# Low parts of the weights moved from VectorE to GpSimd, and the last pair's end computed with whole F32 weights

### What does this kernel compute?

```python
q = x + embed[stage][..., None]
x = x + softmax(q @ f.T) @ f                       # attention, 256 x 256
ctx = causal_ema(x, tau_ctx)
wg = sigmoid(concat([x, ctx]) @ Wg.T + bg)
gated = x * wg
mod = 0.5 + sigmoid(gelu(x @ Wn1.T + bn1) @ Wn2.T + bn2)        # 32 traces
traces = [causal_ema(gated * mod[..., d], tau[d]) for d in range(32)]
temporal = sum_d traces[d] * softmax(blend)[d]
gate = sigmoid(temporal @ Wtemp.T + btemp)
soma = gelu(x @ Wsoma.T + bsoma)
out = (soma * gate) @ Wout.T
x = x + layernorm(out) * gamma + beta
```

### What does the change do?

GpSimd makes all low parts of the weights, and VectorE none. ScalarE's high parts come later in its list. The third weight part (output and temporal weights) is loaded into a tensor of its own, `last_weights`, and stays there. For the last pair `temporal_rows` and `output_rows` multiply in F32 on these whole weights, one matmul in place of three, and the casts and subtractions that split the sum and the gated value are gone. The orders of the engines are new in the opening, in the second pair's stage (left out below) and in the last pair's.

```diff
@@ -162,7 +162,9 @@
...
         once = prod[:, :, :, :].rearrange("p i t n -> p (i t n)")
-        raw = [once[:, PARTS[0]:PARTS[1]], once[:, PARTS[1]:PARTS[2]], acc[:, 1].rearrange("p t n -> p (t n)")]
+        last_weights = sb("last_weights", [P, 2 * CT * D])
+        WoF, WtF = (last_weights[:, i * CT * D:(i + 1) * CT * D].rearrange("p (t n) -> p t n", n=D) for i in range(2))
+        raw = [once[:, PARTS[0]:PARTS[1]], once[:, PARTS[1]:PARTS[2]], last_weights[:, :]]
         rev = once[:, WC:WC + S + P]
...
@@ -350,6 +352,19 @@
...
+            def weights_low(i):
+                pool.wait_ge(w_high[i], 1)
+                at = slice(PARTS[i], PARTS[i + 1] if i else 2 * CT * D)
+                n = at.stop - at.start
+                if i == 0:
+                    hidden = raw[0][:, n:].rearrange("p (t n) -> p t n", n=P)[:, :, 0:P // 2]
+                    pool.tensor_tensor(Wn1[0][:, :, P // 2:], hidden, Wn1[0][:, :, 0:P // 2].bitcast(F32),
+                                       ALU.subtract).then_inc(c_wn1, 1)
+                pool.tensor_tensor(WL[:, at], raw[i][:, 0:n], WH[:, at].bitcast(F32), ALU.subtract).then_inc(w_low[i], 1)
+                if i == 0:
+                    pool.tensor_tensor(WL[:, WC:], both_x, WH[:, WC:].bitcast(F32), ALU.subtract).then_inc(c_wlow, 1)
...
@@ -439,9 +454,12 @@
...
             first.residual_beta()
+            weights_low(0)
             first.next_keys_low()
+            weights_low(1)
             second.next_queries()
             first.leaving()
+            weights_low(2)
             second.add(1)
...
@@ -457,9 +475,9 @@
...
             second.add(15)
-            second.next_keys_low()
             second.leaving()
             second.residual_beta()
+            second.next_keys_low()
...
@@ -656,12 +674,6 @@
...
-                def sum_high_rows(b):
-                    need(act, o_ps, (s - 1) * 2)
-                    need(act, sum_dv, (s - 1) * 2 + b + 1)
-                    act.copy(tailh[:, :, of(b)], acc[:, pa, :, of(b)]).then_inc(acch_sb, 1)
...
@@ -669,11 +681,6 @@
...
-                def gated_high_rows(b):
-                    need(act, sg_dv, (s - 1) * 2 + b + 1)
-                    act.copy(tailh[:, :, of(b)], attP[:, b].rearrange("p (e s) -> p e s", s=S)).then_inc(sgh_sb, 1)
...
@@ -798,20 +803,19 @@
...
             first.exps(1)
-            weights_high(1)
             first.prob_high(0)
...
             near_high(range(0, 4))
+            near_high(range(4, 8))
+            near_high(range(8, 12))
             weights_high(0)
-            near_high(range(4, 8))
             first.x2_high(0)
...
             first.x2_high(1)
+            first.next_keys_high()
             first.x2_whole(1)
-            near_high(range(8, 12))
+            first.context_high(0)
             second.exps(0)
-            first.context_high(0)
-            first.next_keys_high()
             second.exps(1)
...
@@ -820,12 +824,14 @@
...
             first.hidden_high()
+            first.context_put(1)
             near_high(range(12, 16))
-            first.context_put(1)
             first.mods_tanh()
             first.keep_mods()
+            weights_high(1)
             first.gate_tanh(0)
             first.gate_tanh(1)
+            weights_high(2)
             first.keep_turned_mods()
...
@@ -895,24 +900,20 @@
...
             last.sum_high(0)
-            last.soma_gelu(0)
             last.sum_high(1)
...
             last.keep_gated(1)
+            last.soma_gelu(0)
             last.temporal_tanh(0)
...
             last.squares(0)
-            final.sum_high_rows(0)
             last.squares(1)
-            final.sum_high_rows(1)
+            last.variance()
             final.tanh_rows(0)
-            final.gated_high_rows(0)
             final.tanh_rows(1)
-            last.variance()
-            final.gated_high_rows(1)
             final.squares_rows(0)
...
@@ -1065,21 +1066,21 @@
...
-                    need(pe, accl_dv, (s - 1) * 2 + b + 1)
+                    need(pe, sum_dv, (s - 1) * 2 + b + 1)
                     for e in range(CT):
                         for k in range(CT):
-                            ins = thrice(attP[:, b, e * S:(e + 1) * S], blocks(Wt, k, e),
-                                         (tailh[:, k, of(b)], taill[:, k, of(b)]), k == 0, k == CT - 1)
+                            ins = pe.matmul(attP[:, b, e * S:(e + 1) * S], WtF[:, k, e * P:(e + 1) * P],
+                                            acc[:, pa, k, of(b)], start=(k == 0), stop=(k == CT - 1))
                     ins.then_inc(tg_ps, 1)
...
-                    need(pe, sgl_dv, (s - 1) * 2 + b + 1)
+                    need(pe, sg_dv, (s - 1) * 2 + b + 1)
                     for t in range(ST):
...
                         for k in range(CT):
-                            ins = thrice(attP[:, b, t * D:(t + 1) * D], (tailh[:, k, at], taill[:, k, at]),
-                                         [w[:, k, :] for w in Wo], k == 0, k == CT - 1)
+                            ins = pe.matmul(attP[:, b, t * D:(t + 1) * D], prod[:, 0, k, at], WoF[:, k, :],
+                                            start=(k == 0), stop=(k == CT - 1))
                     ins.then_inc(o_ps, 1)
...
@@ -1234,11 +1235,11 @@
...
             first.scores(1)
-            turn_leave()
             spin(tailP[:, 1], 14)
             first.turn_prob(0)
+            first.turn_prob(1)
             turn_wrep()
-            first.turn_prob(1)
+            turn_leave()
             spin(tailP[:, 1], 10)
...
@@ -1374,23 +1375,23 @@
...
             last.near_unit(3)
+            last.near_unit(4)
             last.soma_sums(1)
-            last.near_unit(4)
+            last.near_unit(5)
             last.turn_gated(0)
-            last.near_unit(5)
+            last.near_unit(6)
             last.turn_gated(1)
-            last.near_unit(6)
             last.near_unit(7)
-            last.states(0, 0)
             last.near_unit(8)
             last.near_unit(9)
+            last.states(0, 0)
+            last.near_unit(10)
             last.states(0, 1)
-            last.near_unit(10)
             last.near_unit(11)
-            last.temporal(0)
+            last.states(1, 0)
             last.near_unit(12)
             last.near_unit(13)
-            last.states(1, 0)
+            last.temporal(0)
             last.near_unit(14)
...
@@ -1541,17 +1542,6 @@
...
-            def weights_low(i):
-                dve.wait_ge(w_high[i], 1)
-                if i == 0:
-                    dve.tensor_tensor(WL[:, WC:], both_x, WH[:, WC:].bitcast(F32), ALU.subtract).then_inc(c_wlow, 1)
-                at = slice(PARTS[i], PARTS[i + 1])
-                dve.tensor_tensor(WL[:, at], raw[i], WH[:, at].bitcast(F32), ALU.subtract).then_inc(w_low[i], 1)
-                if i == 0:
-                    dve.wait_ge(w_low[0], 1)
-                    dve.tensor_copy(Wn1[0][:, :, P // 2:], Wn1[1][:, :, P // 2:].bitcast(F32)).then_inc(c_wn1, 1)
...
@@ -1572,6 +1562,9 @@
...
                         need(dve, g_dv, s * 2 + u + 1)
+                    if u == CT and not z:
+                        dve.wait_ge(w_low[1], 1)
+                        dve.wait_ge(c_wlow, 1)
                     need(dve, near_ps, s * NU + u + 1)
...
@@ -1613,24 +1606,12 @@
...
-                def sum_low_rows(b):
-                    need(dve, acch_sb, (s - 1) * 2 + b + 1)
-                    dve.tensor_tensor(taill[:, :, of(b)], acc[:, pa, :, of(b)], tailh[:, :, of(b)].bitcast(F32),
-                                      ALU.subtract).then_inc(accl_dv, 1)
...
                     v = attP[:, b].rearrange("p (e s) -> p e s", s=S)
-                    dve.scalar_tensor_tensor(out=v, in0=v, scalar=1.0, in1=soma[:, pa, :, of(b)],
+                    dve.scalar_tensor_tensor(out=prod[:, 0, :, of(b)], in0=v, scalar=1.0, in1=soma[:, pa, :, of(b)],
                                              op0=ALU.add, op1=ALU.mult).then_inc(sg_dv, 1)
-                def gated_low_rows(b):
-                    need(dve, sgh_sb, (s - 1) * 2 + b + 1)
-                    dve.tensor_tensor(taill[:, :, of(b)], attP[:, b].rearrange("p (e s) -> p e s", s=S),
-                                      tailh[:, :, of(b)].bitcast(F32), ALU.subtract).then_inc(sgl_dv, 1)
...
@@ -1830,61 +1811,59 @@
...
             power_row()
-            even_rows()
+            reversed_row()
             first_queries(0)
-            reversed_row()
             first_queries(1)
...
             first.least(0)
-            halved_columns()
             keep_bias_rows()
...
             blend_weights()
-            gate_weights()
-            keep_leave()
+            mods_weights()
+            even_rows()
+            first.row_inverse()
             keep_wrep()
             first.prob_low(0)
-            first.row_inverse()
             first.prob_low(1)
+            gate_weights()
+            near_low(range(0, 4))
+            first.residual(0)
+            keep_leave()
```

(108 more changed lines are left out.)

### What did one profiled run look like?

The page is one execution under the profiler, slowest core; times in us unless marked ns, Lnnn a source line. Parts: engine busy times, 40 slices in busy tenths (PEclk is TensorE's granted clock), DMA queues, the critical chain, the costliest instruction groups (busy, mean ns, idle before and its releaser), DMA issues.

```text
span 619.8 us, 12635 instructions
## 1 busy us (share of the span) xinstructions
PE 599.0 (97%) x3884; PEld 541.8 (87%) x3884; DVE 567.7 (92%) x1116; ACT 379.0 (61%) x835; POOL 458.7 (74%) x331
## 2 busy tenths in 40 slices
PE   7789999999999999999999999999999999999995
PEld 5577989898998989899898989989898998989794
DVE  6999899999999999899999999999998999999976
ACT  5685565847566584756658475665847566584424
POOL 2337886977878697787879778786977868696781
PEclk9979999999999999999999999999999999999999
DMA  6631040311304031130403113040311304100001
GB/s 207 201 119 35 8 146 38 117 37 47 141 34 152 34 116 36 44 143 34 150 36 118 34 45 141 34 146 40 117 35 38 148 34 143 47 0 2 35 1 69
DMA packets 14928, 48.02 MB, mean 77 GB/s; under 512 B 1938, under 2 KB 2104, under 8 KB 14904
## 3 DMA queue, kind: packets, MB, share of 16 engines
q1 hardware_dynamic: 14904, 47.73, 21.8%
HBM read 39.30 MB, written 8.42 MB: 77 GB/s over the span
## 4 chain that ended last, share of the span: by engine, by line
PE 76%; DVE 12%; ACT 4%; issue 4%; POOL 3%; DVEq 0%; POOLq 0%; ACTq 0%
PE nearP L996 11%; PE recP L1109 8%; PE tailP L1135 6%; PE tailP L1211 5%; PE attP L1021 5%; PE tailP L962 4%; PE attP L973 4%; PE attP L962 4%; PE attP L964 3%; PE attP L963 3%; PE tailP L963 3%; PE tailP L964 3%; PE recP L1170 3%; POOL acc L380 2%; PE recP L1169 2%
## 5 line engine op out<-in xcount | busy, mean ns | idle before, releaser
L380 POOL TENSOR_TENSOR acc<-acc,prod 128x960 f32<-128x960 f32 (+14 forms) x240 | 293.7, 1224 | 115.1 <-DVE prod L1591 103.5
L1591 DVE TENSOR_TENSOR prod<-nearP,gT 128x384 f32<-128x384 f32 (+10 forms) x351 | 176.0, 517 | 27.4 <-PE nearP L996 23.8
L996 PE MATMUL nearP<-ms,near 128*128 128x256 f32 (+4 forms) x512 | 154.0, 363 | 1.8 <-DVE prod L1591 1.1
L996 PEld LDWEIGHTS nearP<-ms,near 128*128 128x128 f32 x512 | 89.1, 189 | 15.7 <-issue 2.4
L1109 PE MATMUL recP<-gn,lv 128*128 128x256 f32 x256 | 61.3, 379 | 0.2 <-ACT gn L584 0.2
L1021 PE MATMUL attP<-kT,xT 128*128 128x256 f32 x240 | 58.5, 389 | 0.7 <-DVE xT L1457 0.7
L1021 PEld LDWEIGHTS attP<-kT,xT 128*128 128x128 f32 x240 | 46.8, 196 | 9.0 <-DVE xT L1457 1.6
L1109 PEld LDWEIGHTS recP<-gn,lv 128*128 128x128 f32 x256 | 46.9, 189 | 5.5 <-issue 0.7
L640 ACT CAST x2h<-attP 128x512 fp32r<-128x512 f32 x32 | 18.8, 588 | 52.3 <-PE attP L973 52.2
L363 POOL TENSOR_TENSOR knl<-kn,knh 128x1024 fp32r<-128x1024 f32 x16 | 38.4, 2400 | 13.1 <-ACT knh L559 13.1
L357 POOL TENSOR_TENSOR xT<-bias,xT 128x1024 f32<-128x1024 f32 x15 | 35.8, 2390 | 15.8 <-DMA bias<-bias_rows 15.8
(11 more groups left out here) (215 smaller groups left out, 1803.2 us busy)
## 6 DMA issues: line engine op xcount, KB each, us to landing
xT<-in_x_chn SPq DMA_DIRECT2D x16, 512.0 KB, 4.4
kT<-in_f_chn SPq DMA_DIRECT2D x16, 512.0 KB, 6.1
kn<-in_f_pos SPq DMA_DIRECT2D x16, 512.0 KB, 3.3
xn<-in_x_pos SPq DMA_DIRECT2D x16, 512.0 KB, 3.3
out<-y SPq DMA_DIRECT2D x15, 512.0 KB, 2.7
bias<-bias_rows SPq DMA_DIRECT2D x15, 256.0 KB, 5.3
prod<-in_weights SPq DMA_DIRECT2D x1, 640.0 KB, 7.1
acc<-in_weights SPq DMA_DIRECT2D x1, 512.0 KB, 4.0
```

The source lines that it names most:

```text
L380: pool.tensor_tensor(d, d, src, ALU.add).then_inc(near_pool, 1)
L996: ins = pe.matmul(p[:, at:at + CHN * k], near[:, j, t * P:(t + 1) * P], ms[:, pr, :].rearrange("p (c k) -> p c k", k=CH)[:, :, 0:k], start ...
L1591: dve.tensor_tensor(dst, src, gv, ALU.mult).then_inc(near_dv, 1)
```

### How long did it take before?

| what | value |
|---|---|
| time, median of 3 | 619.57 us (619.28 to 620.79) |
| the profiled execution | 621.56 us, span 619.8 us |
| PE busy | 599.0 us, 97% of the span |
| DVE busy | 567.7 us, 92% |
| POOL busy | 458.7 us, 74% |
| ACT busy | 379.0 us, 61% |
| PE busy in 0-15, 15-30, 30-45, 45-60 us | 11.88, 11.84, 12.51, 13.39 us |
| PE busy in 600-610, 610-620 us | 8.68, 3.54 us |

### What happened to the run time?

Run time stayed within half a per cent, down by 0.24%.

The kernel after takes 619.52 us (median of 20 runs, 618.96 to 620.03), the kernel before 620.99 us in 20 runs beside it (619.25 to 623.66). The ratio is 0.9976, with a 95% interval of 0.9967 to 0.9986: 1.5 us or 0.24% faster, where 7 to 8 us were forecast. The runs of before lie in two groups, near 619.3 and near 621.3 us, with one at 623.66, and its traced run (621.56 us, span 619.8) is one of the upper group; the traced run after took 619.27 us, span 617.5, so the two traces differ by 2.3 us. The table gives that difference, and not the 1.5 us of the medians.

A forecast was written before the change was run, and what follows sets the result against it. TensorE was taken as nearly always busy from 60 to 588 us, leaving gains only at the two ends: opening 3, last pair 1, end 3.7, sum 7.7 us, a little taken off for waits: 612.6 us, range 609.5 to 616.5.

The forecast's parts named there:

- the opening: Start of the kernel, where TensorE waits for VectorE: weight work leaves VectorE for GpSimd, about 3 us gained.
- the last pair's additions: Last pair: GpSimd's row of additions starts after a near product behind the state matmuls; the new order gains 1 us.
- the serial end: After the last pair's sum: 2.7 us from casts and subtractions, 1 us from F32 matmuls, together 3.7 us.
- 6.6 us of weight work: Opening: VectorE's work ahead of the parts of x2 and the context, 3.65, 2.26 and 0.68 us, leaves VectorE.
- VectorE's shorter queue should bring it to about 3 us: Opening: with two later low parts also off the path to the first near products, the gain grows from near 1 us.
- its case for the other side: GpSimd's 7.5 us of weight work stretches VectorE and delays additions: opening loses 5 us, end gains 4, 620.6 us; slower 0.03.
- The delay of the second pair's additions: Opening, in the slower case: GpSimd's 7.5 us of weight work (3200 columns) delays these additions; part of 5 us lost.
- the immediate gain near 1 us: Opening: GpSimd's low parts, ready near 31 us against a hidden product start of 32.5 us, hold the first gain there.
- Two casts and two subtractions: End: a cast of 0.63 us and subtraction of 0.70 us leave the sum's path and the gated value's: 2.7 us.
- F32 matmuls of 256 columns follow each other at about 0.22 us: End: three split ones take 0.35 us, so each group of four saves 0.5 us, two on the path: 1 us.
- A term put at nothing: End: the first root slips in earlier, but the scaling of the pair before stands between the two sums: net zero.

### Why the gain was a fifth of what was forecast

**The direction was right, and the size was wrong.** The forecast was 612.6 us, with 3 us from the opening, 1 us from the last pair's additions and 3.7 us from the serial end. The kernel took 619.52 us against 620.99, 1.5 us or 0.24% less. The two traces differ by 2.3 us: 0.65 us of it were there at 575 us, the last additions brought 0.2 us more, and the end 1.4 us. A time within 0.3% of the kernel before had been given a chance of 0.05.

**The main cause: VectorE's freed time was taken back by GpSimd's running instructions.** The forecast said that 6.6 us of weight work would leave VectorE, and that TensorE would start its hidden product (x2 by the first weights of the modulation), for which it waits for VectorE's low part of the context, the earlier for it, about 3 us in all. The work did leave. But the new orders put the centring of the output weights and the three halvings of the bias columns, which read and write SBUF only, into the very stretch from 21 to 32 us in which GpSimd now works without a gap. There, the halvings took 2.43 us and two centring operations 2.87 us. With the halvings alone put earlier the kernel took 617.43 us; with the centring put earlier as well, 615.49 us, 4.0 us less than after the change, for the same work on every engine. In that last run the two centring operations took 0.62 us, and an operation of two columns took 0.17 us, where it had taken 1.84 us when it fell into a GpSimd instruction and ended as that ended. The Trainium skill says the same in "SBUF — State Buffer", section "Who interferes with whom": copies, casts and `tensor_scalar` in a two-port mode, and operations with two SBUF inputs when GpSimd reads SBUF, share ports with GpSimd, and the later one blocks until the earlier instruction is over; an operation with at most one SBUF input outside those modes does not. The traces agree with both halves: the near low parts (subtractions for the weights of the decay, with one of their two operands in PSUM) took 1.65 us beside GpSimd and without it, and the sum over each row of the output weights, with one SBUF input, 0.68 us in both cases.

**The sign of it had been in the profile before.** There, a low part of 1280 columns took 3.65 us (from 22.52) and a cast of 128 columns 2.26 us (from 26.20) on VectorE. GpSimd's timeline of the same time:

```profile
22.46 2.35 POOL L357 TENSOR_TENSOR xT<-bias,xT 128x1024 f32<-128x1024 f32 x1 [9.53 <-DMA bias<-bias_rows]
24.77 3.60 POOL L415 TENSOR_TENSOR x2b<-x2n,gamma_beta 128x1024 f32<-128x1024 f32 x1
```

The low part began behind the first of these and ended 1.36 us after it; the cast ended with the second, within 0.1 us. The forecast called them stretched by GpSimd and booked their removal as a gain; it left out that whatever follows in their place is stretched too, above all when GpSimd gets the removed work and has fewer gaps. The step "VectorE's shorter queue should bring it to about 3 us" failed: the hidden product started at 32.66 us, where it had started at 32.49, and the opening was worth 0.35 us at the first scores after 70 us (73.46 us before, 73.11 after). The forecast had the stretch by GpSimd in its case for the other side, at 5 us lost in the opening and 620.6 us: right in kind and too dear. The delay of the second pair's additions that it named with it did not show, as those scores came earlier and not later.

**GpSimd's low parts did not hold the hidden product.** The forecast had them ready near 31 us, and the immediate gain near 1 us for that. They were ready at 28.46 us, and the product started at 32.66, released by VectorE. Even with the halvings and the centring both put earlier it was VectorE that released it, at 29.67 us, though GpSimd's part, ready at 29.11, was then close behind.

**The clock has a share that the forecast did not count.** TensorE waited 3.9 us before the change and 5.3 us after it ahead of the hidden product, and in both the granted clock then stood at 0.50, its level of 1.2 GHz: in the windows of 2 us that is some 6 us of the kernel before (from 32 to 38) and some 3 us of the kernel after. With the halvings earlier the wait was 3.2 us, and the clock fell too; with the wait at 1.8 us it stayed at 1.00, and the stretch from the hidden product to the first near product (the first of the decay's products) took 11.7 us in place of 12.8. Between the kernels before and after that stretch hardly changed in the traces (12.96 and 12.83 us). The times of the kernel before go with the clock: of 13 runs beside the experiments, the two with a mean granted clock of 0.998 and 0.999 took 619.3 and 619.4 us, and the eleven with 0.992 to 0.996 took 621.0 to 621.8 us. The kernel after had 0.992 to 0.996 in all of its 20 runs. So the change gained about 2 us against the eleven and nothing against the two. The only trace of the kernel before has a mean clock of 0.994; where the two runs kept theirs is not shown.

**The end: the removed steps were right, the price of F32 was not.** Two casts and two subtractions were to save 2.7 us, and they did leave the chain. The step "F32 matmuls of 256 columns follow each other at about 0.22 us" failed: the profile shows each F32 matmul as two pieces, so that eight matmuls are sixteen pieces and 3.47 us, 0.43 us each. Three split ones take about 0.35 us (0.117 us apart). Back to back, a group of four costs 1.73 us against 1.40, 0.33 us more and not 0.5 less; from its first piece to the tanh behind it the F32 form took 1.93 us against 1.71. The Trainium skill, "FP8 and Floating Point Precision", section "TensorE Precision Notes", has a true F32 matmul take four passes; that agrees, with 0.43 us for 256 columns where a single-pass matmul follows at 0.117.

**The fillers stayed, and became the chain.** The ten filler transposes ahead of each of the last pair's two products, whose results nothing reads, once filled a wait: before the change the first group was over at 604.4 us while the product had to wait for its operand until 605.64. With casts and subtractions gone the operand is there at 603.3 us, and the fillers run until 604.07; the second group runs from 607.54 to about 608.6, while the gated value is ready at 607.4. Without both groups the kernel took 617.69 us, 1.8 us less, of which the end accounts for 1.4. So the end that the forecast put at 3.7 us less came to 1.4 us less (16.9 to 15.4 us), and would have come to 2.8 us (14.1).

**A term put at nothing was not quite nothing.** The forecast let the scaling of the pair before come out at net zero. Before the change the first root of the last pair stood behind that scaling: its variance was ready at 613.17 us and it started at 614.02. After the change it followed its variance at once (611.51 and 611.59). What this alone is worth in time was not tried.

**The new end is what the change gained.** With the casts, the subtractions, the triple matmuls and the place of that scaling put back and all else left, the kernel took 620.70 us, 1.2 us more, at a ratio to before of 0.9997 (0.9986 to 1.0009).

**The last pair's new order gave little.** Taking the state matmuls behind the near products was to bring 1 us. The last addition ended 0.86 us earlier, and 0.65 us of that lead was there at 575 us already (the last gate products began at 575.11 us before, at 574.46 after). About 0.2 us is left for it. That split was read from the traces and not tried by itself, and why the lead grew from 0.35 us at 73 us to 0.65 at 575 was not found.

### What carries over to other kernels?

Before moving work to GpSimd, list what VectorE does in those microseconds. Scalings, casts and subtractions on SBUF alone waited for the GpSimd instruction that was running, however small they were (two columns took 1.84 us in place of 0.17); those with an operand in PSUM, and the sum over rows, did not. Put the former where GpSimd is idle. When a wait is shortened, look at what was put there to fill it: here fillers that cost nothing before turned into the chain. And count matmuls from the program and not from the profile's pieces before pricing one form against another.

### What did the runs show beside that?

- GpSimd was held in its turn: in the kernel before its residual sum, started at 24.77 us, took 3.60 us, beside VectorE's subtraction that was still running until 26.17 us, and 2.36 us after the change.
- Without the filler transposes the granted clock held 1.00 from 600 to 610 us, and the eight F32 output matmuls took 3.72 us against 3.62 with them: in this end the fillers gave next to nothing back.
